# Reordering the tail of the last attention and the quantised last layer

**Trace summary.** One profiled execution on the slowest core, in us unless ns is written; L12 is line 12 of the kernel. 1 busy time (PEld: TensorE's weight loads), 2 busy tenths in 40 slices (PEclk: granted clock), 3 DMA queues, 4 the chain that ended last, 5 costly groups with the idle time before them and its releaser, 6 DMA issues.

```text
span 398.9 us, 6473 instructions
## 1 busy us (share of the span) xinstructions
PE 290.0 (73%) x2117; PEld 223.0 (56%) x2117; DVE 239.7 (60%) x746; ACT 150.7 (38%) x343; POOL 157.7 (40%) x183
## 2 busy tenths in 40 slices
PE   4969589997651999999917899662698933774533
PEld 3544336886540899999813577652376632552213
DVE  3573756997575154563366999675133217458876
ACT  2425217887212223232311688621254410410361
POOL 2349331333403377756314134420567532503102
PEclk9996859998855799999965999865699985555556
DMA  8980000000112677776230000010212210000001
GB/s 271 427 356 2 0 0 2 2 2 1 54 53 84 208 221 242 231 246 211 76 112 0 2 2 1 2 47 8 39 34 54 49 55 25 0 2 1 0 0 53
DMA packets 17988, 31.64 MB, mean 79 GB/s; under 512 B 2402, under 2 KB 9572, under 8 KB 17316
## 3 DMA queue, kind: packets, MB, share of 16 engines
q1 hardware_dynamic: 15524, 26.24, 19.4%
q0 software_dynamic: 2432, 4.99, 4.6%
HBM read 26.63 MB, written 4.59 MB: 78 GB/s over the span
## 4 chain that ended last, share of the span: by engine, by line
PE 43%; DVE 30%; issue 9%; DMA 6%; POOL 6%; ACT 4%; SPq 0%; DVEq 0%; POOLq 0%; ACTq 0%
PE bank L494 36%; DVE arena L1254 6%; DVE mx L1360 5%; PE bank L512 3%; DMA arena<-token_rows,row_from 3%; DVE stats L1265 3%; POOL result_rows L442 2%; POOL arena L427 2%; ACT yT L1003 1%; DVE y L1274 1%; DMA x<-x_in 1%; POOL rstd L375 1%; PE bank L681 1%; DVE hmx L1728 1%; DMA arena<-result_rows 1%
## 5 line engine op out<-in xcount | busy, mean ns | idle before, releaser
L1254 DVE TENSOR_TENSOR arena<-arena,bank 128x512 f32<-128x512 f32 (+1 forms) x38 | 23.6, 620 | 56.3 <-PE bank L494 55.4
L406 POOL TENSOR_TENSOR arena<-arena 128x512 f16<-128x512 f32 (+1 forms) x32 | 28.6, 915 | 61.2 <-ACT arena L1101 61.2
L427 POOL DMA_INDIRECT arena<-token_rows,row_from x38 | 37.0, 974 | 38.7 <-DVE row_from L1494 27.8
L442 POOL DMA_INDIRECT result_rows<-arena,row_to x38 | 37.5, 987 | 34.8 <-DVE arena L1522 29.4
L512 PE MATMUL bank<-pack_a_sb,y 128*128 128x128 f32 x64 | 17.1, 409 | 37.9 <-DVE y L1274 35.8
L494 PE MATMUL bank<-kblk,arena 128*128 128x385 f32 (+3 forms) x112 | 41.7, 517 | 1.6 <-ACT arena L1070 0.9
L1152 ACT ACTIVATE arena<-bank 128x512 f32<-128x512 f32 (+1 forms) x38 | 20.7, 544 | 47.8 <-PE bank L494 47.8
L494 PE MATMUL bank<-d_sb,arena 128*128 (+1 forms) x274 | 37.2, 276 | 1.8 <-DVE arena L1522 1.8
L1003 ACT ACTIVATE yT<-bank 128x512 f32<-128x512 f32 x16 | 9.6, 598 | 69.6 <-PE bank L512 69.6
L512 PEld LDWEIGHTS bank<-pack_a_sb,y 128*128 128x128 f32 x64 | 11.0, 180 | 43.7 <-issue 37.3
L494 PEld LDWEIGHTS bank<-d_sb,arena 128*128 128x128 f32 (+1 forms) x274 | 33.6, 192 | 2.7 <-issue 2.7
(11 more groups left out here) (270 smaller groups left out, 604.4 us busy)
## 6 DMA issues: line engine op xcount, KB each, us to landing
g_ring<-gate SPq DMA_DIRECT2D x23, 256.0 KB
u_ring<-up SPq DMA_DIRECT2D x23, 256.0 KB
d_sb<-down SPq DMA_DIRECT2D x1, 2048.0 KB, 14.4
d_sb<-down SPq DMA_DIRECT2D x1, 1536.0 KB, 23.0
token_rows<-y SPq DMA_DIRECT2D x6, 256.0 KB, 2.2
g_sb<-gate SPq DMA_DIRECT2D x1, 1408.0 KB, 17.1
u_sb<-up SPq DMA_DIRECT2D x1, 1408.0 KB, 19.8
pack_d_sb<-pack_d SPq DMA_DIRECT2D x1, 1175.0 KB, 10.0
```

The source lines that it names most:

```text
L406: pool.tensor_tensor(prT[:, t % 2, 1, c0 * P:c1 * P], prF[:, c0 * P:c1 * P], prT[:, t % 2, 0, c0 * P:c1 * P], ALU.subtract)\
L427: pool.indirect_dma_start(xsl[:, s % XR, :], None, token_rows[k], row_of(row_from, s))\
L442: pool.indirect_dma_start(result_rows[k], row_of(row_to, s), ysl[:, s % YR, :], None)\
L1254: return dve.tensor_tensor(o, a, b, op)
```

**Old kernel.**

| what | value |
|---|---|
| median of 3 runs | 402.32 us |
| the profiled execution: time, span | 400.68 us, 398.9 us |
| busy: PE, DVE, ACT, POOL | 290.0, 239.7, 150.7, 157.7 us |
| share of the chain that ended last: PE, DVE, POOL, ACT | 43%, 30%, 6%, 4% |
| 344 to 369 us, end of the attention: PE, DVE, POOL busy; granted clock | 15.39, 16.99, 8.60 us; 0.50 |
| 369 to 383 us, first half of the layer: PE, DVE, ACT busy; granted clock | 7.16, 12.41, 6.65 us; 0.50 |
| 383 to 399 us, its second half: PE, DVE, ACT, POOL busy; granted clock | 6.10, 10.37, 5.01, 2.79 us; 0.61 |

**Computes.**

```python
def quant_act_uint8(x):
    s = jax.lax.stop_gradient(jnp.maximum(jnp.max(x), EPS)) / 255.0
    q = jnp.clip(jnp.round(x / s), 0.0, 255.0) * s
    return (_ste(x, q), s)
...
def quant_bias_int32(b, s_in, s_w):
    s = jax.lax.stop_gradient(s_in * s_w)
    q = jnp.round(b / s) * s
    return _ste(b, q)

def quant_linear(x, w, b):
    xq, s_in = quant_act_uint8(x)
    wq, s_w = quant_weight_int8_perchannel(w)
    bq = quant_bias_int32(b, s_in, s_w)
    return jnp.einsum('btd,fd->btf', xq, wq) + bq
h = jax.nn.relu(quant_linear(x, w1, b1))
return quant_linear(h, w2, b2)
...
x = x + jnp.tanh(g_xattn[3]) * _L3_xattn_ref(_layernorm(x, axis=-1), ctx_1024, ctx_1024, ...)
x = x + jnp.tanh(g_ffn[3]) * _L3_ffn_ref(_layernorm(x, axis=-1), ...)
```

**Modification.**

1. The two bias products of the dense layer go from just ahead of each dense product to just behind the product with kvb of the same batch, earlier in TensorE's program.
2. The maximum of y is taken over x: row maxima of x per tile, less the mean, times rstd, then the maximum over the tiles. y itself is written by ACT, from x with nmr (minus mean times rstd) and rstd; DVE computes nmr, for batch 0 behind the variances of batch 1's dense output.
3. The maximum is spread in one hop: a product of gm, broadcast to 128 columns, with the identity gives all partition maxima on every partition, and DVE reduces them there.
4. The rows of scale and bias are computed as columns by POOL, spread by two such products between the first two and the last two chunks of the second product of batch 0, and copied by ACT. DVE scales and rounds chunk 3 of batch 0 itself, ahead of the seven that ACT scales. The second product goes chunk by chunk and no longer tile by tile, and POOL instead of DVE makes the last sum of batch 0.

```diff
--- before.py
+++ after.py
@@ -273,8 +273,8 @@
         yq = region([P, B, S])
         yqb = region([P, B, S], BF16)
         hmx = sb("hmx", [P, 8])
+        xtop = sb("xtop", [P, NT])
         e3 = region([P, NT, D])
-        rowd = region([P, 2, P])
         rowb = region([P, 2, P])
 
         block = ctx.enter_context(nc.Block())
@@ -346,7 +346,7 @@
             tokens_out(1)
             results_in(1, TILES2)
             for b in range(B):
-                sp.wait_ge(sem("x_done"), 7 * B + b + 1)
+                sp.wait_ge(sem(f"final{b}"), 1)
                 sp.dma_start(out[b].rearrange("(t p) d -> p t d", p=P),
                              xs[8][:, TPB * b:TPB * b + TPB, :]).then_inc(sem("stored"), 16)
             sp.wait_ge(sem("stored"), 32)
@@ -481,11 +481,20 @@
                     gated_bias(6, "beta", 3)
             norm(7)
 
+            pool.wait_ge(sem("s2"), 1)
+            link(pool.tensor_tensor(sx[:, 8:9], sx[:, 8:9], w("fb2"), ALU.mult))
+            link(pool.tensor_scalar(sx[:, 8:9], sx[:, 8:9], ROUND, ROUND, ALU.add, ALU.subtract))
+            link(pool.tensor_tensor(sx[:, 9:10], sx[:, 7:8], tg[:, 7:8], ALU.mult))
+            pool.tensor_tensor(sx[:, 10:11], sx[:, 8:9], sx[:, 9:10], ALU.mult).then_inc(sem("rowc"), 1)
             pool.wait_ge(sem("rowb"), 1)
             for b in range(B):
                 s = slice(TPB * b, TPB * b + TPB)
                 pool.tensor_tensor(xb[:, s, :], xs[7][:, s, :], along(rowb[:, 1, :], TPB), ALU.add)\
                     .then_inc(sem("biased"), 1)
+            pool.wait_ge(sem("biased"), 1)
+            pool.wait_ge(sem("e3m"), 1)
+            pool.tensor_tensor(xs[8][:, 0:TPB, :], e3[:, 0:TPB, :], xb[:, 0:TPB, :], ALU.add)\
+                .then_inc(sem("final0"), 1)
 
 
         @block.tensor
@@ -921,6 +930,7 @@
                         ins = mm(bank[A3_BANK[b][t // 2]][:, (t % 2) * 256:(t % 2) * 256 + D + HEADS],
                                  q3T[:, b, t * P:t * P + P], kvb[:, b, :])
                     ins.then_inc(sem("a3_ps"), 1)
+                    mm(bank[1 + b][:, :], ones[0:1, :], along(row("db")[0:1, :], TPB), stop=False)
 
                 def regrouped(b):
                     pe.wait_ge(sem("a3"), b + 1)
@@ -931,7 +941,6 @@
                     ins.then_inc(sem("a3T_ps"), 1)
 
                 def dense(b):
-                    mm(bank[1 + b][:, :], ones[0:1, :], along(row("db")[0:1, :], TPB), stop=False)
                     pe.wait_ge(sem("a3T"), b + 1)
                     for t in range(TPB):
                         ins = mm(bank[1 + b][:, t * P:t * P + P], a3T[:, b, t * P:t * P + P], w("dw"),
@@ -946,9 +955,7 @@
             def spread_max(n):
 
                 pe.wait_ge(sem("gm"), n + 1)
-                pe.transpose(bank[7][0:1, 0:P], gm[:, n:n + 1], ident).then_inc(sem("gmT_ps"), 1)
-                pe.wait_ge(sem("gmr"), n + 1)
-                mm(bank[7][:, P:P + 1], ones[0:1, :], gmr[0:1, n:n + 1]).then_inc(sem("gmb_ps"), 1)
+                mm(bank[7][:, 0:P], gm[:, n:n + 1].to_broadcast([P, P]), ident).then_inc(sem("gmb_ps"), 1)
 
             def ffn3():
                 spread_max(0)
@@ -963,15 +970,17 @@
                             pe.wait_ge(sem("x_done"), 7 * B)
                         mm(bank[1 + c][:, :], f1qT[:, c, :], yqb[:, b, :]).then_inc(sem("h3_ps"), 1)
                 spread_max(1)
-                for n in range(2):
-                    pe.wait_ge(sem("rowd"), n + 1)
-                    mm(bank[0][:, n * P:n * P + P], ones, rowd[:, n, :]).then_inc(sem("rowb_ps"), 1)
-                for b in range(B):
-                    for t in range(TPB):
-                        for c in range(4):
-                            pe.wait_ge(sem("h3b"), 4 * b + c + 1)
+                for b in range(B):
+                    for n, c in enumerate((3, 0, 1, 2) if b == 0 else range(4)):
+                        pe.wait_ge(sem("h3b"), 4 * b + n + 1)
+                        for t in range(TPB):
                             ins = mm(bank[5 + b][:, t * P:t * P + P], h3b[:, c, b, t * P:t * P + P],
-                                     f2qT[:, c, :], start=c == 0, stop=c == 3)
+                                     f2qT[:, c, :], start=n == 0 and t == 0, stop=n == 3 and t == TPB - 1)
+                        if b == 0 and n == 1:
+                            pe.wait_ge(sem("rowc"), 1)
+                            for j in range(2):
+                                spread = mm(bank[0][:, j * P:j * P + P], sx[:, 9 + j:10 + j].to_broadcast([P, P]), ident)
+                            spread.then_inc(sem("rowb_ps"), 1)
                     ins.then_inc(sem("e3_ps"), 1)
 
             prep0()
@@ -1203,6 +1212,13 @@
                 for b in range(B):
                     act.wait_ge(sem("a3T_ps"), b + 1)
                     act.activation(a3T[:, b, :], bank[3 + b][:, :], ACT.Copy).then_inc(sem("a3T"), 1)
+                for b in range(B):
+                    act.wait_ge(sem("nmr"), B + b + 1)
+                    for t in range(TPB):
+                        i = TPB * b + t
+                        act.activation(y[:, i, :], xs[7][:, i, :], ACT.Identity, bias=nmr[:, i:i + 1],
+                                       scale=rstd[:, i:i + 1]).then_inc(sem("y"), 1)
+                    norm_T(7, (b,))
 
             def ffn3():
                 act.wait_ge(sem("sc1"), 1)
@@ -1215,8 +1231,13 @@
                 act.wait_ge(sem("sh3"), 1)
                 for b in range(B):
                     for c in range(4):
-                        act.activation(h3[:, c, b, :], h3[:, c, b, :], ACT.Copy, bias=ROUND, scale=sx[:, 6:7])\
-                            .then_inc(sem("h3r"), 1)
+                        if b == 0 and c == 3:
+                            act.wait_ge(sem("rowb_ps"), 1)
+                            act.activation(rowb[:, :, :].rearrange("p n d -> p (n d)"), bank[0][:, 0:2 * P], ACT.Copy)\
+                                .then_inc(sem("rowb"), 1)
+                        else:
+                            act.activation(h3[:, c, b, :], h3[:, c, b, :], ACT.Copy, bias=ROUND, scale=sx[:, 6:7])\
+                                .then_inc(sem("h3r"), 1)
 
             act.wait_ge(sem("pool_k"), 3)
             table_set(0, ACT.Exp)
@@ -1235,7 +1256,6 @@
             moe(1)
             norm_T(6)
             att3()
-            norm_T(7)
             ffn3()
 
 
@@ -1670,9 +1690,16 @@
                 a3_of(0)
                 floor(1)
                 a3_of(1)
+                def negated(b):
+                    dve.wait_ge(sem("ln_rstd"), 7 * B + b + 1)
+                    dve.scalar_tensor_tensor(nmr[:, tiles(b)], mv[:, tiles(b), 0], -1.0, rstd[:, tiles(b)],
+                                             ALU.mult, ALU.mult).then_inc(sem("nmr"), 1)
+
                 for b in range(B):
                     dve.wait_ge(sem("o3_ps"), b + 1)
                     var3(b, bank[1 + b])
+                    if b:
+                        negated(0)
                     dve.wait_ge(sem("q3_var"), B + b + 1)
                     dve.wait_ge(sem("gtg"), 1)
                     for t in range(TPB):
@@ -1686,27 +1713,25 @@
                         i = TPB * b + t
                         ins = dve.scalar_tensor_tensor(xs[7][:, i, :], o3[:, i, :], rsq[:, i:i + 1], xb[:, i, :],
                                                        ALU.mult, ALU.add)
-                    link(ins)
-                    dve.tensor_copy(marker[:, :], xs[7][:, i, 0:1]).then_inc(sem("x_done"), 1)
+                    ins.then_inc(sem("x_done"), 1)
                     norm_stats(7, b)
 
-                for b in range(B):
-                    norm_y(7, b)
-                    dve.wait_ge(sem("y"), NT * 7 + TPB * (b + 1))
-                    ins = dve.tensor_reduce(hmx[:, b:b + 1], y[:, tiles(b), :], AX.XY, ALU.max)
-                link(ins)
-                tt(gm[:, 0:1], hmx[:, 0:1], hmx[:, 1:2], ALU.max).then_inc(sem("gm"), 1)
-
-            def spread_max(n, col):
-
-                dve.wait_ge(sem("gmT_ps"), n + 1)
-                dve.tensor_reduce(gmr[0:1, n:n + 1], bank[7][0:1, 0:P], AX.X, ALU.max).then_inc(sem("gmr"), 1)
+                link(dve.tensor_reduce(xtop[:, :], xs[7][:, :, :], AX.X, ALU.max))
+                negated(1)
+                link(tt(xtop[:, :], xtop[:, :], mv[:, :, 0], ALU.subtract))
+                link(tt(xtop[:, :], xtop[:, :], rstd[:, :], ALU.mult))
+                dve.tensor_reduce(gm[:, 0:1], xtop[:, :], AX.X, ALU.max).then_inc(sem("gm"), 1)
+
+            def spread_max(n, col, done):
+
                 dve.wait_ge(sem("gmb_ps"), n + 1)
-                link(dve.tensor_scalar(sx[:, col:col + 1], bank[7][:, P:P + 1], 1e-8, 1.0 / 255.0, ALU.max, ALU.mult))
-                link(dve.reciprocal(sx[:, col + 1:col + 2], sx[:, col:col + 1]))
+                link(dve.tensor_reduce(gmr[:, n:n + 1], bank[7][:, 0:P], AX.X, ALU.max))
```

(47 more changed lines are left out.)

**Effect.** New time over old: 1.0121, so slower.

The changed kernel took 406.68 us, the median of 4 runs (405.47 to 407.59), against 401.65 us of the kernel before beside it (4 runs, 400.63 to 403.01). The ratio is 1.0121, with a 95% interval from 1.0073 to 1.0170: slower by 5.0 us. A ratio in this document, and the median of the kernel before that stands beside it, leaves out slow runs, those more than 1.5% above the fastest of the same kernel.

A forecast was written before the change was run, and what follows sets the result against it. From 344 us on, one chain between DVE, PE and POOL at a granted clock of 0.50 to 0.61 bounds the kernel; +1.8, +2.6, -0.2, -0.9 and -1.6 sum to +1.7 us: 404.0 us, range 401.6 to 406.0.

The forecast's parts named there:

- DVE's wait for batch 0's rstd: Dense layer's normalising: DVE waits behind batch 1's variances while POOL makes rsq of batch 1 first, +2.6 us.
- the bias products: Dense layer on PE: the first delays batch 1's query transposes, the second batch 0's regrouping; together +1.8 us.
- the last layer's tail: From ACT's scaling on: scaling starts about 1 us sooner, ACT waits for POOL's rows, POOL's sums meet DVE's roundings; -1.6 us.
- one last DVE sum of 0.69 goes to POOL: End of the last layer: DVE hands over a sum of 0.69 us, counted within the -1.6 us.
- The maximum over x: Before quantising: saves DVE's writing of y, but its spread on PE stands behind y's transposes; only -0.9 us.
- a marker copy: A marker copy is dropped, giving back 0.2 us.
- Roundings next to POOL's sums: Last layer: POOL's two sums of 2.79 us fall on DVE's roundings, seven of which took 4.57 us beside them before.

**Why the prediction was wrong.**

The forecast was 404.0 us, +1.7 us, in a range of 401.6 to 406.0. The kernel became slower by 5.0 us, to 406.68. The loss comes from three additions to the chain that ends the program: POOL's closing drain (2.8 us), DVE's wait for batch 0's rstd (2.4) and the bias products (1.8). The forecast had only the last two. The main cause is the one it left out, which is also the largest.

- The step that failed lies in the last term of the sum, -1.6 us for the last layer's tail: that "one last DVE sum of 0.69 goes to POOL" was booked as a gain, and its effect on the end of POOL's program was put at nothing. It made POOL's last operation end at 399.26 us in place of 391.09, and POOL's program closes with a drain that ends 6.3 us behind its last operation. Before, that drain was over at 397.4 us, ahead of the stores; after, it ends at 405.6, 2.9 us behind SyncE's own close at 402.7, and the kernel ends only then. With this sum alone put back on DVE, the stretch from the first product with kvb to the end fell from 59.40 to 56.64 us. With nothing but a 0.10 us operation of POOL added at the end of the kernel before, it rose from 53.58 to 57.36 us. The trace of before held the drain, on a line that no table of busy time lists; the forecast rested on the rows of work alone.
- The bias products were forecast to cost 1.8 us. With them alone put back the stretch fell by 1.75 us. The mechanism was as told: the first delays the transposes of batch 1, and the second the regrouping.
- DVE's wait for batch 0's rstd was forecast to cost 2.6 us, because POOL's program makes rsq of batch 1 first. DVE stood idle 2.65 us, and with nmr alone moved behind batch 1's new x the stretch fell by 2.36 us.
- The maximum over x was forecast to give 0.9 us, and a marker copy that DVE no longer makes 0.2. The step that holds both, from batch 1's new x to the first quantising, gave 0.62. gm was ready at 376.30, but the spreading product came only at 377.83, behind y's transposes, as foreseen; ACT's four operations for y took 1.65 us.
- The last layer's tail, up to DVE's last sum, was forecast to give 1.6 us: ACT starts to scale about 1 us sooner, and POOL takes over a sum of 0.69. It gave 1.04. The first part was right: ACT started 1.41 us behind the second maximum in place of 2.44. The second gave next to nothing: from ACT's start to the end of DVE's last sum it was 10.43 us before and 10.42 after, and 10.51 with that sum alone put back on DVE. DVE's remaining sum took 0.95 us beside POOL's, against 0.69 before. ACT then waited 1.82 us for the rows, as foreseen, but POOL's four column operations (389.89 to 391.85) account for little of it by the trace: TensorE's first products ran until 391.74, its spread waited 0.16 us for POOL and took 1.22 us itself. What another order would be worth there was not tried.

Roundings next to POOL's sums were rightly foreseen as dear: a rounding of DVE took 0.41 us alone and up to 1.48 us while POOL summed. The Trainium skill's page "SBUF — State Buffer", section "Who interferes with whom", says that DVE shares one pair of ports with GpSimd, and that for DVE operations which use this pair, tensor_scalar in its two-port modes among them, whoever issues first blocks the other for the whole instruction; the trace fits this, with these two numbers, but doesn't show which ports an operation used.

With all three additions taken back, the kernel took 398.23 us against 398.77 us of the kernel before beside it, ratio 0.9988 (0.9946 to 1.0029): the loss is gone.

**What to carry to other kernels.**

Before work is handed to an engine at the end of a program, look at when that engine's program closes, not only at when it is free: here 6.3 us of POOL's drain lay hidden behind the last operations and the stores, and one sum of 1.26 us brought 2.9 us of it to light. Where each engine runs its program in order, cost a wait by the program of the engine that is waited for: here POOL made rsq of batch 1 ahead of the rstd that DVE waited for. Work that is moved earlier is free only where its engine then idles: each bias product of 2.07 us held TensorE's next products up. Where the part ahead of the change scatters by 3 us, read edits of 2 us as stretches of the trace from a common instruction.

**What the runs showed of the hardware.**

POOL's closing drain ended 6.2 to 6.4 us behind POOL's last operation whatever that was: a sum of 1.26 us, two sums of 2.67 to 2.79 us together or a memset of 0.10 us. What it does in this time is open; whether the indirect transfers that POOL issued earlier in this kernel matter wasn't tried.

The granted clock of the same products differed from one kernel's execution to another: 0.50 (1.2 GHz) with the bias products alone put back, 1.00 (2.4 GHz) with all three edits, where the bias product took 1.12 in place of 2.07 us and the batch's variances came 1.94 us earlier. These two ran on different chips, and what decided the clock wasn't tried. In the rows just ahead of it TensorE had been busy 2.69 of 3.00 us at 0.50, and 2.73 of 3.00 in the run where the clock stayed at 0.50.
